# Attention, routing and experts in one block instead of two

**Trace summary.** How to read it: one execution, slowest core, us unless ns; L and a number is a source line. 1 busy time by engine, 2 the same in 40 slices (tenths; PEclk the granted TensorE clock), 3 DMA queues, 4 the chain that set the end, 5 groups by cost and what they waited for, 6 DMA issues and landing times. The chain is left out here.

```text
span 544.3 us, 10462 instructions
## 1 busy us (share of the span) xinstructions
PE 429.4 (79%) x3107; PEld 397.6 (73%) x3107; DVE 413.7 (76%) x880; ACT 313.8 (58%) x767; POOL 324.8 (60%) x365
## 2 busy tenths in 40 slices
PE   4969989899978887979979956440623799999995
PEld 4969989898867786878878855230513699999994
DVE  6697785464399599999999999999979255655654
ACT  2447666665846565657667655435352566666660
POOL 3645753025397798998988988855425777730000
PEclk9999999999998899889989987655555699999999
DMA  5111070000000010010020020020066466765562
GB/s 158 29 29 29 29 224 1 0 2 1 2 1 0 1 40 1 1 40 0 2 79 0 1 77 2 1 77 0 17 173 185 138 181 199 209 201 164 159 181 81
DMA packets 37316, 36.96 MB, mean 68 GB/s; under 512 B 7228, under 2 KB 26844, under 8 KB 37132
## 3 DMA queue, kind: packets, MB, share of 16 engines
q1 hardware_dynamic: 35612, 32.82, 20.4%
q0 software_dynamic: 1504, 3.08, 2.4%
q10 hardware_dynamic: 144, 0.38, 0.2%
HBM read 27.00 MB, written 9.27 MB: 67 GB/s over the span
## 5 line engine op out<-in xcount | busy, mean ns | idle before, releaser
L1237 PE MATMUL scores_ps<-nT_all 128*128 128x128 f32 x576 | 77.2, 287 | 5.3 <-ACT values L671 3.7
L1237 PEld LDWEIGHTS scores_ps<-nT_all 128*128 128x128 f32 x576 | 73.6, 203 | 7.7 <-ACT values L671 4.3
L1246 PE MATMUL pv_ps<-n_aug,expo 128*128 128x129 f32 x576 | 76.1, 284 | 2.5 <-ACT pv_sb L617 2.5
L1246 PEld LDWEIGHTS pv_ps<-n_aug,expo 128*128 128x128 f32 x576 | 71.9, 200 | 3.6 <-issue 1.9
L484 POOL TENSOR_TENSOR pool_products<-queries_keys 128x1024 f32<-128x1024 f32 x24 | 56.2, 2362 | 10.8 <-ACT values L677 8.1
L1588 PE MATMUL y_ps<-w_now,hidden_T 128*128 128x128 f32 x432 | 59.5, 281 | 2.3 <-DVE y_bias L1759 1.7
L494 POOL TENSOR_TENSOR pool_products<-pool_probs,values 128x1024 f32<-128x1024 f32 x24 | 55.6, 2352 | 8.4 <-DVE pool_probs L1006 8.4
L1578 PE MATMUL hT_ps<-xT_sorted,w_now 128*128 x432 | 58.9, 281 | 0.8 <-ACT w_now L1637 0.8
L1539 POOL DMA_INDIRECT h_all<-expert_rows,source x47 | 47.1, 1003 | 17.0 <-issue 10.2
L608 ACT ACTIVATE expo<-scores_ps,shift_col 128x384 f32<-128x384 f32 x96 | 52.7, 574 | 7.4 <-PE scores_ps L1237 5.4
L1588 PEld LDWEIGHTS y_ps<-w_now,hidden_T 128*128 128x128 f32 x432 | 52.4, 191 | 5.8 <-issue 4.3
(11 more groups left out here) (227 smaller groups left out, 1028.9 us busy)
## 6 DMA issues: line engine op xcount, KB each, us to landing
w_now<-w SPq DMA_DIRECT2D x54, 256.0 KB
expert_rows<-h_all SPq DMA_DIRECT2D x6, 512.0 KB, 4.6
out<-y SPq DMA_DIRECT2D x46, 64.0 KB
x_in<-xT SPq DMA_DIRECT2D x7, 375.0 KB, 3.0
h_rows<-h SPq DMA_DIRECT2D x5, 512.0 KB, 3.2
w_sb<-w SPq DMA_DIRECT2D x1, 2048.0 KB, 8.7
h_all<-expert_rows,source POOLq DMA_INDIRECT x47
tokw_sb<-tok_w SPq DMA_DIRECT2D x3, 192.0 KB, 4.5
```

Source lines behind the costliest of these rows:

```text
L1237: last = pe.matmul(bank[:, m * P:(m + 1) * P], nT_all[:, l, at:at + P], nT_all[:, l, j * P:(j + 1) * P], start=True, stop=True)
L1246: last = pe.matmul(pv_ps[:, 0:D + 1], expo[l % 2][:, m, :], n_aug[:, l, m, :], start=(m == 0), stop=(m == POS - 1))
```

**Old kernel.**

| | before |
|---|---|
| time, median of 3 runs | 546.43 us (546.15 to 547.11) |
| the profiled execution, its own time | 546.07 us |
| its span | 544.3 us |
| busy, PE / DVE | 429.4 us (79%) / 413.7 us (76%) |
| busy, ACT / POOL | 313.8 us (58%) / 324.8 us (60%) |
| PE busy, 370 to 380 us of the span | 0.00 us at granted clock 0.50 |
| PE busy, 400 to 545 us | 117.81 us at granted clock 0.89 |

**Computes.**

```python
h = L0_tok(x)                       # window-3 convolution, tanh/sigmoid gates, scan c = f*c + (1-f)*z
h = h + attn0(layernorm(h))         # per sequence: softmax(n n^T) n, times n
h = h + L0_ffn(layernorm(h))        # a decoder of marked features
h = h + attn1(layernorm(h))         # 8 heads over the 8 sequences at one position
h = h + moe(layernorm(h))

def moe(x):                         # 5,984 tokens, 8 experts, one expert a token
    logits = xf @ Wg + bg
    pmax, routes = max(softmax(logits)), argmax(softmax(logits))
    xs = xf * pmax
    out_tok[i] = relu(xs[i] @ W1[routes[i]] + b1) @ W2[routes[i]] + b2
    return out_tok[argsort(routes)] # the rows sorted by expert
```

**Change tried.** The second block's code moves, engine by engine, behind the first block's code in the same block; its tiles are still laid over those of the first stages. In the place of the barrier stand waits: TensorE waits for the last tile's three masked one-hots (a semaphore of their own, `hot_ready`) and for the logits of the gate bank to have been read; VectorE waits for all scaled expert rows before it writes the one-hots of the places; ScalarE waits for the last first-half residual before it writes `row_ps`. GpSimd's table is made during the last position tile, ahead of the value products. VectorE's two constants (`upto`, `ones_row`) are set between two routing steps of the last tile. ScalarE's copy of the row numbers goes ahead of the scaling of the last expert rows but one tile. The last tile's normalized rows and the PSUM banks of the hidden layer lie at other addresses. The part named "third gate bank" (`gate_bank`, one score bank for each of the last tile's three parts) reads the same before and after.

```diff
             SHARED = POS - 1
+            hot_ready = sem("last_one_hot_ready")
...
-            n3_last = nT_all[:].rearrange("p s t -> p (s t)")[:, 0:SEQS * D].rearrange(
+            n3_last = nT_all[:].rearrange("p s t -> p (s t)")[:, SEQS * (TP - D):].rearrange(
...
+        early.close()
+        rows.close()
+        with ExitStack() as c_:
...
-            hT_ps = [pb(f"hT_ps{u}", [P, 512], scope=c_) for u in range(DEEP)]
+            hT_ps = [pb(f"hT_ps{u}", [P, 512], scope=c_) for u in (DEEP - 1, *range(DEEP - 1))]
+            hT_ps = hT_ps[1:] + hT_ps[:1]
...
             with nc.Block() as block:
                 @block.sync
...
                     store_expert_rows(POS - 1)
                     for u in range(2):
                         sp.wait_ge(h3_stored[u], 16 * (POS // 2))
+                    sp.dma_start(y[:, 0:TILES - 1, :], ...).then_inc(y_loaded, 16)
...
                 @block.gpsimd
...
+                    order = Order(pool, s_poolc)
+                    def make_spread():
+                        pool.memset(y[:, TILES - 1, :], 0.0)
+                        order.link(pool.memset(spread_to[:], 0.0))
...
                         if i + 1 < POS:
                             scales_h2(i + 1, 1)
+                        if i == POS - 1:
+                            make_spread()
                         for n in range(4):
                             value_product(i, n)
...
                 @block.scalar
...
+                    act.wait_ge(h3_own, POS)
+                    act.activation(row_ps[:], p_row, ACT.Copy).then_inc(s_row, 1)
                     expert_rows(last - 1, last - 1, ALL_L)
                     for part in parts3(last):
                         gate_exp(*part)
                     for part in parts3(last):
                         expert_rows(last, *part)
+                    for i in range(POS):
+                        part = slice(i * SEQS, (i + 1) * SEQS)
+                        act.wait_ge(is_k_made, i + 1)
...
                 @block.vector
...
                         if i == POS - 1:
-                            order_b.link(dve.tensor_scalar(oh, oh, valid[:], None, ALU.mult))
+                            dve.tensor_scalar(oh, oh, valid[:], None, ALU.mult).then_inc(hot_ready, 1)
+                            dve.wait_ge(hot_ready, k - SHARED + 1)
...
                     route(last, *own_part)
                     route_weight(last - 1, *parts3(last - 1)[0])
+                    dve.memset(upto[:, 0:1], 0.0)
+                    order_b.link(dve.memset(ones_row[:], 1.0))
                     route(last, *first_part)
                     route(last, *last_part)
                     for part in parts3(last):
                         route_weight(last, *part)
+                    order = Order(dve, s_dvec)
+                    dve.wait_ge(s_cnt, 1)
+                    order.link(dve.tensor_tensor_scan(upto[:, 1:1 + COUNTS], ones_row[:],
+                                                      total_ps[:, 0:COUNTS], 0.0, ALU.mult, ALU.add))
...
+                    dve.wait_ge(s_row, 1)
+                    dve.wait_ge(xs_ready, done3(POS - 1))
+                    for i in range(POS):
...
                 @block.tensor
...
                         transpose_n3(last, g)
                         gate(last, *part)
+                    flat = onehot[:].rearrange("p e l i -> p (e l i)")
+                    pe.wait_ge(hot_ready, len(parts3(POS - 1)))
+                    pe.wait_ge(lg_done, SHARED)
+                    pe.matmul(total_ps[:, 0:COUNTS], ones_b[:], flat, start=True, stop=True).then_inc(s_cnt, 1)
+                    pe.matmul(before_ps[:, 0:COUNTS], before_b[:], flat, start=True,
+                              stop=True).then_inc(s_cnt, 1)
...
-            with nc.Block() as block:
-                @block.sync
...
-                @block.vector
-                def _(dve):
-                    order = Order(dve, s_dvec)
-                    dve.memset(upto[:, 0:1], 0.0)
-                    order.link(dve.memset(ones_row[:], 1.0))
-                    dve.wait_ge(s_cnt, 1)
...
```

More of the change, by code:

```diff
@@ L330, in kept, with sc, groups, wait_hidden @@
                 return s_turn("p", i, 1, 3) + 1
+        early.close()
+        rows.close()
+        with ExitStack() as c_:
+            def sc(name, shape, dt=f32):
+                return sb(name, shape, dt, scope=c_)
+            ROUND = 1.5 * (1 << 23)
+            GROUP = 4
+            BACK = 3
+            SPAN = BACK + GROUP
+            END = PAIRS + BACK
+            EXP_BITS, TILE_BITS = 3, 6
+            WORDS = END + GROUP
+            COUNTS = EXPERTS * SLOTS
+            words = sc("words", [P, 2, WORDS], i32)
+            experts_of, tiles_of = words[:, 0, :], words[:, 1, :]
+            owned = sc("owned", [P, PAIRS])
+            upto = sc("upto", [P, 1 + COUNTS])
+            by_expert = upto[:, 0:COUNTS].rearrange("p (e s) -> p e s", e=EXPERTS)
+            to_expert = upto[:, 1:1 + COUNTS].rearrange("p (e s) -> p e s", e=EXPERTS)
+            ones_row = sc("ones_row", [P, COUNTS])
+            spot = sc("spot", [P, COUNTS])
+            place = sc("place", [P, SLOTS])
+            place_k = sc("place_k", [P, SLOTS])
+            place_r = sc("place_r", [P, SLOTS])
+            hot_r = sc("hot_r", [P, SLOTS, P], bf16)
+            is_k = sc("is_k", [P, SLOTS, TILES], bf16)
+            hot_k = sc("hot_k", [P, SLOTS, 2, TILES], bf16)
+            source = sc("source", [P, TILES], u32)
+            limits = sc("limits", [P, 3, EXPERTS])
+            start, stop, jump = (limits[:, n, :] for n in range(3))
+            tile_of = sc("tile_of", [P, 2, EXPERTS])
+            count, has, cincl, sel = (sc(name, [P, EXPERTS]) for name in (
+                "pair_count", "expert_used", "pairs_upto", "expert_here"))
+            passed = sc("experts_passed", [P, EXPERTS])
+            picked = sc("limits_picked", [P, 3, EXPERTS])
+            three = sc("limits_here", [P, 3])
+            vals = sc("pair_values", [P, 4])
+            spread_to = sc("spread_to", [P, 4, WORDS])
+            spread_now = sc("spread_now", [P, 4, WORDS])
+            from_row = sc("from_row", [P, PAIRS])
+            y = sc("y", [P, TILES, D])
+            W1_SLOTS, W2_SLOTS, DEEP, AHEAD_W1 = 3, 4, 3, 2
+            w1_now = [sc(f"w1_now{u}", [P, FC, P]) for u in range(W1_SLOTS)]
+            w2_now = [sc(f"w2_now{u}", [P, FC, D]) for u in range(W2_SLOTS)]
+            x_sorted = h_all[:].rearrange("p i l d -> p (i l) d")
+            xT_sorted = sc("xT_sorted", [P, TILES, P])
+            hidT = [sc(f"hidden_T{u}", [P, FC, P]) for u in range(DEEP)]
+            yb = sc("y_bias", [P, D])
+            x_ps = [pb(f"x_ps{u}", [P, 512], scope=c_) for u in range(2)]
+            hT_ps = [pb(f"hT_ps{u}", [P, 512], scope=c_) for u in (DEEP - 1, *range(DEEP - 1))]
+            hT_ps = hT_ps[1:] + hT_ps[:1]
+            y_ps = [pb(f"y_ps{u}", [P, 512], scope=c_) for u in range(2)]
+            row_ps = pb("row_ps", [P, P], scope=c_)
+            before_ps, total_ps, source_ps, words_ps = hT_ps[0], hT_ps[1], y_ps[0], y_ps[1]
+            s_cnt, is_k_made = sem("counted"), sem("is_k_made")
+            r_made, kp_made, ks_made = sem("one_hot_r_made"), sem("k_by_row_made"), sem("k_by_slot_made")
+            s_row, s_spread, s_values = sem("row_numbers_copied"), sem("spread_made"), sem("pair_values_ready")
+            s_words = sem("words_spread")
+            s_inv, s_source = sem("sources_summed"), sem("sources_ready")
+            s_pairs, s_dvec, s_poolc = sem("pairs_listed"), sem("vector_order_c"), sem("gpsimd_order_c")
+            w2_loaded = [sem(f"w2_loaded{u}") for u in range(W2_SLOTS)]
+            w1_copied = sem("w1_copied")
+            y_loaded, s_out = sem("h_rows_loaded"), sem("out_stored")
+            gathered = [sem(f"rows_gathered{u}") for u in range(GROUP)]
+            x_done, xT_ready = sem("x_transposed"), sem("xT_ready")
+            up_done = sem("up_done")
+            even_ready, odd_ready = sem("even_hidden_ready"), sem("odd_hidden_ready")
+            down_done, y_read, y_added = sem("down_done"), sem("y_read"), sem("y_added")
+            LAG = EXPERTS
+            def groups(n):
+                return [(t, min(GROUP, n - t)) for t in range(0, n, GROUP)]
+            def wait_hidden(eng, t):
+                if t % 2 == 0:
+                    eng.wait_ge(even_ready, t // 2 + 1)
+                else:
+                    eng.wait_ge(odd_ready, t // 2 + 1)
+            def packed_words(eng, table, bits, n):
+                return lambda t: eng.value_load(table[0:1, bass.ds(t, 1)], min_val=0,
+                                                max_val=(1 << bits * n) - 1)
+            BOUNDED = "the packed lines are bounded above by EXPERTS - 1 and TILES - 1"
+            def entry(eng, word, bits, k, top):
+                value = eng.snap((word >> (bits * k)) & ((1 << bits) - 1))
```

(248 more changed lines are left out.)

174 lines of the change are left out of this document (18 added, 156 removed).

**Estimate beforehand.** One serial chain was taken to bound the kernel there: VectorE's last softmax sums, the running sum, the pair listing the expert stage awaits. The running sum 2.7 us earlier, constants' 0.45 us delay included, gave 543.7 us, range 542.2 to 545.2.

**Effect.** Change in run time: -0.35%.

| | before | after |
|---|---|---|
| time, median of 6 runs each | 546.77 us (545.89 to 547.19) | 544.54 us (544.25 to 545.60) |
| after / before | | 0.9965, 95% interval 0.9952 to 0.9977 |
| span of the profiled execution | 544.3 us | 542.7 us |
| busy, PE / DVE | 429.4 / 413.7 us | 427.4 / 413.5 us |
| busy, ACT / POOL | 313.8 / 324.8 us | 313.2 / 325.6 us |

The kernel is 2.23 us faster by the medians; the interval allows 1.3 to 2.6 us (546.77 x 0.0023 and x 0.0048). The busy totals of the two profiles hardly move: work was not removed, a wait was.

A forecast was written before the change was run, and what follows sets the result against it.

The forecast's parts named there:

- TensorE's count would be over ahead of VectorE's last softmax step: Without the barrier TensorE counts from 400.54 us, its 0.48 us matmul over by about 401.2, before VectorE's last sum ends at 401.79.
- The running sum would come 2.7 us earlier: VectorE's running sum over the counts, held only by VectorE's own order, starts at about 402.3 us in place of 404.98.
- The two constants would push the sum back by 0.45 us: Two constants, now among VectorE's routing steps, delay the running sum by about 0.45 us.
- The new wait for all scaled rows would be free: VectorE's wait falls some 4 us later in its chain, when ScalarE, ending near 403.9 us, is done.
- GpSimd's table would fit into its idle time: GpSimd's table, just over 4.5 us, fits into its 8.40 us of waiting in the last tile.
- The reload of `y` would stay where it is and not be the last to arrive: The reload of y still follows the last stored rows, stays in place, and was not the last to arrive.
- The way to a slower time, VectorE slowed by the table beside it,: GpSimd's table slows VectorE's last-tile softmax by about 4.5 us, ending near 548.2 us; chance of slower by over 0.2%: 0.05.
- Everything behind the sum would move as one, with a few tenths of slack: All steps behind the running sum move together, a few tenths of slack either way, so the kernel takes 2.7 us less.

**Why the prediction was right in its mechanism, and where its sizes were off.**

The main cause of the gain is that the counting of tokens no longer waits for ScalarE to scale the last expert rows. That wait was forced by the barrier, though the counts need only the one-hot choices. Before, VectorE's running sum began 3.19 us behind its last softmax step, in two profiles alike; after, 0.03 us. With only that wait put back, and still no barrier, the gap was 2.40 us and the kernel took 546.99 us beside 546.91 us for the kernel before: nothing of the gain was left that the runs could show.

So of the 3.16 us that the gap lost, 2.37 came from no longer waiting for the rows and 0.79 from the block's end; the two constants that VectorE now sets ahead of its last softmax steps took 0.53 back, and 2.63 us remained.

Step by step:

- *TensorE's count would be over ahead of VectorE's last softmax step.* It was: it started 0.05 us behind the last masked one-hot and ended at 402.82 us, and the softmax's last step at 403.51.
- *The running sum would come 2.7 us earlier.* Measured against the steps ahead of it, it came 2.63 us earlier: 3.16 us of gap gone, 0.53 us lost to the constants.
- *The two constants would push the sum back by 0.45 us.* They cost 0.53 us: the memsets of 0.06 and 0.38 us, and 0.09 us of gaps beside them. With them on GpSimd the running sum began at 401.80 us in place of 404.98, and the kernel took 543.76 us, 3.15 us less than the kernel before. The term was 0.1 us too small.
- *The new wait for all scaled rows would be free.* ScalarE ended them at 405.17 us and VectorE came to it at 407.46.
- *GpSimd's table would fit into its idle time.* It did, though it and the memset of `y` ran 5.2 us (366.77 to 372.00) where the forecast had just over 4.5; the row of 4.18 us in the kernel before holds only 11 of the table's 13 steps. 3.23 us of the 8.40 were left.
- *The reload of `y` would stay where it is and not be the last to arrive.* It was issued at 405.78 us in place of 404.43, 0.16 us later beyond the shift of the steps ahead, and landed about 14 us after its issue, near 420 us; the list of pairs, which VectorE waits for next, came only at 422.5.
- *The way to a slower time, VectorE slowed by the table beside it,* did not come about: the four softmax steps took 0.69, 0.70, 0.69 and 0.70 us with the table and without it. The Trainium skill (SBUF — State Buffer, section "SBUF: two separate sides") says that among the engines only the port pair shared by VectorE and GpSimd causes contention, and that a VectorE operation locks this pair in a two-port mode, or with two SBUF inputs against a GpSimd operation that reads SBUF. `head_scores` lies in PSUM and is an input of each of the four steps, so none has two SBUF inputs; the equal durations agree with the rule.
- *Everything behind the sum would move as one, with a few tenths of slack.* It did in the two profiles: 139.3 us from the running sum's start to the span's end before, 139.2 after. But the slack is wider than a few tenths: a second profile of the kernel before had 140.1 us, and the difference arose behind TensorE's first expert matmul.

The forecast time was 543.7 us and the measured one 544.54. Of the 0.8 us between, 0.3 is the reference, whose median was 546.77 us beside the change and not 546.43. The other 0.5 us (2.23 measured, 2.7 forecast) is not pinned to a step; beside the median of 17 runs of the kernel before (546.91 us) it would be 0.3. Within the profiles 2.63 of the 2.7 us are there, and 2.6 is the end of the interval on the runs. From profile to profile the steps ahead of the change shift by up to 1.1 us in code that is the same, and the stretch behind the running sum by up to 0.9 us. Where the steps ahead shifted by 0.6 and 0.8 us, between 178 and 185 us, the granted clock differed, in two profiles of one program too. That such shifts make the missing 0.5 us is likely but not shown. That the program after is slower by a few tenths in its early stages is not excluded: against the first profile of the kernel before, its VectorE steps near 385 us came 1.08 us later and those of the kernel with the rows' wait 0.69 us. The kernel with the constants on GpSimd, which has one block as well, came only 0.07 us later and speaks against it.

The part of the change named after a third gate bank reads the same in both kernels and has no share in the time. The other addresses of the PSUM banks and of the last normalized rows were not tried by themselves.

**What to carry to other kernels.**

Here the barrier between two stages cost less by itself, at most 0.79 us, than by the work that it made the next step wait for without need, 2.4 us. Before taking one out, look in the timeline for the engines that enter it last and ask which of the first steps behind it need their results. What is then put into the freed stretch is better placed on an engine that idles there: 0.44 us of constants on the engine that had become the chain cost 0.53 us of the gain, and nothing on GpSimd.

**What the runs showed of the hardware.**

With the barrier between the blocks, 0.94 us passed from ScalarE's last write to TensorE's first matmul, where a semaphore between the same two instructions took 0.15 us. Within the 0.94 us SyncE issued one more store, until 403.84 us; the last 0.55 us are from there to the matmul at 404.39. The Trainium skill (Advanced Engine Details and Errata, section "Control Flow Timing") gives an unconditional branch about 51 ns; no run here shows a branch by itself.

The granted clock fell and rose at other times in two profiles of one program: 1.00 and 0.83 over 30 to 40 us, 0.92 and 0.50 over 431 to 433 us, with TensorE's first expert matmuls at 427.3 and 427.4 us. With such shifts later instructions moved by 0.4 to 1.0 us, up to more than a third of what the change is worth. A small gain is better read between two instructions of one profile than from the starts in two.
